# First attention: probabilities transposed in 64-row halves into two banks, one unit later, with the wait moved and the casts of x spread

## The chip, the cores and the metric

The kernel runs on one core of one Trainium2 chip. The metric is the time of one execution in device microseconds (us); three runs of the kernel before gave 1479.55, 1474.89 and 1477.64 us, median 1477.64 us.

## What is computed

The program is two layers of cross attention and mixture-of-experts on `x`, 32 blocks of 64 x 256. Only the first attention is touched by the change. It takes the layer-normalised `x`, block by block, as 256 tokens of 64 features, and the block of `ctx` likewise:

```python
xs = jnp.swapaxes(x, 1, 2)            # 256 queries x 64, x layer-normalised
cs = jnp.swapaxes(context, 1, 2)      # 256 keys x 64
q = xs @ W_q                          # 8 heads of 64
k, v = jnp.split(cs @ W_kv, 2, axis=-1)
attn = softmax(einsum('bhqd,bhkd->bhqk', q * 64 ** -0.5, k), axis=-1)
out = einsum('bhqk,bhkd->bhqd', attn, v)
out = out.transpose(0, 2, 1, 3).reshape(b, n, 512) @ W_out + b_out
x = x + jnp.swapaxes(out, 1, 2)
```

All of it is in float32. The rest (a router and experts, a second attention with 16 heads, a second set of experts) follows the first attention and is the same before and after.

## The kernel before

`first_attention` treats two blocks at a time, one in each half of the 128 partitions: a tile. There are 16 tiles, and 8 units in a tile; a unit is two heads of one block, 128 units in all. The order on each engine is written out by hand: a function `step(i, j)` for each engine lists what that engine does for several units that are at different stages, and `Turns.run` emits the first 16 steps, a hardware loop whose body is 16 steps, the last 16, and a few more steps that empty the pipeline. Engines meet through counting semaphores; each engine executes its list strictly in order.

For unit g the stages are these:

- `project` (TensorE, L399): 2 matmuls make the unit's projected queries in `ps_q[:, 0]`. ScalarE casts the high part (`keep_q_high`, L512), VectorE makes the rest (`part_q`, L563).
- `score` (TensorE, L422): 12 matmuls of 64 rows, in pairs on the upper and lower half of the array, into one of two buffers of `ps_s`. It waits for `exp_ready` of the unit two before, which frees its buffer.
- `maxima` (VectorE, L570), `exponents` (ScalarE, L519: four exponentials, each followed by a read-out of its row sums), `denominators` (VectorE, L589), `normalise` (GpSimd, L357).
- `turn_probs` (TensorE, L435): 8 transposes of 128 x 128 of the probabilities into `ps_pT`. `copy_turned` takes one bank of it out on ScalarE (L528) and one on VectorE (L577).
- `values` (TensorE, L448): 4 float32 matmuls (8 passes in the trace) of the transposed probabilities with the context into `ps_o`. `copy_heads` takes it out, on ScalarE for even units (L534) and on VectorE for odd ones (L583).
- once a tile: `turn_context` (TensorE, L409) and `copy_context` (ScalarE, L498) for the next tile; `keep_x_high` (ScalarE, L506), two casts of 64 rows of the next tile's x; `output` (TensorE, L463: 16 passes) and `update` (VectorE, L596).

In step j TensorE does `score(j)`, `turn_probs(j-3)`, `project(j+3)` and `values(j-4)`, ScalarE `keep_q_high(j+2)`, `exponents(j-1)`, `copy_turned(j-3)` and, in even steps, `copy_heads(j-4)`; VectorE `part_q(j+2)`, `maxima(j)`, `denominators(j-1)`, `copy_turned(j-3)` and, in odd steps, `copy_heads(j-4)`. So on VectorE a copy of the transposed probabilities stands behind the denominators, and these wait for the exponentials. The wait that guards `ps_pT` stands at the head of `turn_probs`:

```python
pe.wait_ge(probs_ready, g + 1)
wait(pe, turned_a, g)      # the unit before was copied out of ps_pT by ScalarE
wait(pe, turned_d, g)      # and by VectorE
```

In the trace's rows the tile `o_w` is the memory that holds `probs_T` and half of `heads` in this stage.

Of the kernel before, what the change touches and what calls it, by code (L numbers as in the profile page):

```python
# [13 lines left out]
P = 128  # L14
NB = 32
S = 64
D = 256
# [38 lines left out]
def wait(eng, sem, value):  # L56

    if isinstance(value, int) and value <= 0:
        return
    eng.wait_ge(sem, value)  # L60


class Turns:
# [7 lines left out]
    def exists(self, i, j):  # L71
        return not isinstance(i, int) or 0 <= self.body * i + j < self.steps
# [177 lines left out]
def first_attention(nc, ctx_in, ctx_tile, ctx_twice, ctx_loaded, x_all, stats, mean_var, rstd, ident, score_w, out_w, bias0, room, prefetch):  # L250
    with ExitStack() as ctx:
# [45 lines left out]
        out_done = s.sem("out_done")  # L297
        x_updated = s.sem("x_updated")

        turn = Turns(BODY0, STEPS0, 7)  # L300
        exists = turn.exists

        def tile_of(i, j):
            return 2 * i + j // UNITS

        with nc.Block() as block:
# [81 lines left out]
            def _(pe):  # L388
                def project(i, j):

                    t, g, k, b = tile_of(i, j), BODY0 * i + j, j // UNITS % 2, j % 2
                    pe.wait_ge(x_parted, 2 * t + b + 1)
                    wait(pe, q_ready, g)
                    if (j - 3) % UNITS == 7:
                        wait(pe, ctxT_ready, turn.at_most(tile_of(i, j - 3) + 2, TILES))
                    if (j - 9) % UNITS == UNITS - 1:
                        wait(pe, x_updated, tile_of(i, j - 9) + 1)
                    for part in range(2):
                        last = nc.tensor.matmul(ps_q[:, 0, :], score_w[:, j // 2 % 4, part, :], x_split[:, k, b, :],  # L399
                                                start=(part == 0), stop=(part == 1))  # L400
                    last.then_inc(q_done, 1)
# [22 lines left out]
                                                        ctx_split[own, k, b, cp, :], start=(n == 0), stop=(n == 2))  # L424
                    last.then_inc(scores_done, 1)

                def turn_probs(i, j):
                    g = BODY0 * i + j
                    pe.wait_ge(probs_ready, g + 1)
                    wait(pe, turned_a, g)  # L430
                    wait(pe, turned_d, g)
                    for r in range(2):
                        for kb in range(2):
                            for qb in range(2):
                                last = nc.tensor.transpose(ps_pT[:, r, kb, qb * P:(qb + 1) * P],  # L435
                                                           probs[:, j % 4, 2 * r + qb, kb * P:(kb + 1) * P], ident[:])
                    last.then_inc(turned, 1)

                def values(i, j):
# [14 lines left out]
                def output(i, j):  # L454

                    t = tile_of(i, j)
                    pe.wait_ge(heads_a, UNITS // 2 * (t + 1))
                    pe.wait_ge(heads_d, UNITS // 2 * (t + 1))
                    wait(pe, x_updated, t)
                    pe.wait_ge(q_ready, turn.at_most(BODY0 * i + j + 8, STEPS0))  # L460
                    for pr in range(4):
                        for b in range(2):
                            last = nc.tensor.matmul(ps_q[b * E0:(b + 1) * E0, 1, :], out_w[:, pr, :],  # L463
                                                    heads[j // UNITS % 2][:, b, pr, :], start=(pr == 0), stop=(pr == 3),
                                                    skip_group_check=True)
                    last.then_inc(out_done, 1)

                def step(i, j):
                    if exists(i, j):
                        score(i, j)  # L470
                    if exists(i, j - 3):
                        turn_probs(i, j - 3)
                    if j % UNITS == 6 and exists(i, j + UNITS):
                        turn_context(i, j + UNITS)
                    out_now = (j - 5) % UNITS == UNITS - 1 and exists(i, j - 5)
                    if exists(i, j + 3) and not out_now:
                        project(i, j + 3)
                    if exists(i, j - 4):
                        values(i, j - 4)
                    if out_now:  # L480
                        output(i, j - 5)
                        if exists(i, j + 3):
                            project(i, j + 3)

# [6 lines left out]
            def _(act):  # L491
                def copy_context(i, j):
                    t = tile_of(i, j)
                    act.wait_ge(ctxT_done, t + 1)

                    act.wait_ge(q_done, 1 if isinstance(t, int) and t == 0 else BODY0 * i + j - UNITS + 3)
# [3 lines left out]
                def keep_x_high(i, j):  # L500
# [3 lines left out]
                    for b in range(2):  # L504
                        r = slice(b * S, (b + 1) * S)
                        nc.scalar.copy(x_split[r, k, b, :], xn[r, k, :]).then_inc(x_high, 1)  # L506

                def keep_q_high(i, j):
                    g = BODY0 * i + j
# [14 lines left out]
                def copy_turned(i, j):  # L524
                    g = BODY0 * i + j
                    act.wait_ge(turned, g + 1)
                    wait(act, pv_done, g - 1)
                    nc.scalar.copy(probs_T[:, j % 2, 0], ps_pT[:, 0]).then_inc(turned_a, 1)  # L528
# [21 lines left out]
                keep_x_high(0, 0)  # L550
                copy_context(0, 0)
                for j in range(2):
                    keep_q_high(0, j)
# [3 lines left out]
            def _(dve):  # L557
# [15 lines left out]
                def copy_turned(i, j):  # L573
                    g = BODY0 * i + j
                    dve.wait_ge(turned, g + 1)
                    wait(dve, pv_done, g - 1)
                    nc.vector.tensor_copy(probs_T[:, j % 2, 1], ps_pT[:, 1]).then_inc(turned_d, 1)  # L577

                def copy_heads(i, j):
                    t, b = tile_of(i, j), j % 2  # L580
# [10 lines left out]
                def update(i, j):  # L591
                    t = tile_of(i, j)
                    dve.wait_ge(out_done, t + 1)

                    dve.wait_ge(q_high, turn.at_most(BODY0 * i + j + 9, STEPS0))
# [7 lines left out]
                    nc.vector.bn_stats(tile_stats(stats, t), x_all[:, t, :])  # L603

                def step(i, j):
                    if (j - 6) % UNITS == UNITS - 1 and exists(i, j - 6):
                        update(i, j - 6)
                    if exists(i, j + 2):
                        part_q(i, j + 2)
                    if (j - 7) % UNITS == UNITS - 1 and exists(i, j - 7):  # L610
                        take_stats(i, j - 7)
# [4 lines left out]
                    if exists(i, j - 3):  # L616
                        copy_turned(i, j - 3)
                    if j % 2 == 1 and exists(i, j - 4):
                        copy_heads(i, j - 4)

                for j in range(2):
                    part_q(0, j)
# [1473 lines left out]
```

## Time and profile before

| | |
|---|---|
| median of three runs | 1477.64 us |
| the profiled execution's own time | 1478.21 us |
| its span, first to last instruction | 1476.1 us |
| mean granted TensorE clock | 0.955 |
| TensorE matmuls busy, of the span | 1341.4 us (91%) |
| VectorE / ScalarE / GpSimd busy | 855.2 / 858.1 / 680.9 us |
| first attention, about 20 to 487 us: ScalarE exponentials with read-outs | 239.9 + 123.3 us |
| 1024 transposes of the probabilities (L435), matmuls busy | 140.6 us |

"Busy" is the time in which at least one instruction of the engine is under way; PE are TensorE's matmuls, PEld its weight loads, which overlap them, DVE is VectorE, ACT ScalarE, POOL GpSimd. In a timeline a row is a run of like instructions: its start, the time from the start of the first to the end of the last, and how many (x8). A matmul's row ends when its result has landed; the next one starts earlier.

### The profile page before, as it was taken

The page shows a single profiled execution, that of the slowest core. Times are in us where ns is not written, and L with a number is a line of the kernel's source. Part 1 is how long each engine was busy: PE and PEld are TensorE (multiplying, and loading weights), DVE is VectorE, ACT ScalarE, POOL GpSimd, SP SyncE. Part 2 cuts the span into 40 slices and gives each one's busy share as a digit, 9 for nine tenths or more (in the row PEclk, how much of TensorE's full clock was granted, in tenths as well). Part 3 has the DMA queues.
Part 4 walks back from the last instruction along what each step waited for, and adds up shares of the span by engine and source line. Part 5 has one row for each costly group of instructions (what it writes and reads, how often), then busy time and mean ns, then how long its engine had stood idle before and what let it go on. Part 6 is the DMA issues. An engine that isn't in the chain of part 4 may idle for free. (4 is left out here: it accounts for less than half of the span.)

```text
span 1476.1 us, 30724 instructions
## 1 busy us (share of the span) xinstructions
PE 1341.4 (91%) x9436; PEld 1120.7 (76%) x9436; DVE 855.2 (58%) x1835; ACT 858.1 (58%) x2830; POOL 680.9 (46%) x585
## 2 busy tenths in 40 slices
PE   3999999999999689890799999999999975899998
PEld 2777777777777678670588888888888865899998
DVE  3777777777777555126556666566665634444444
ACT  2888878888888323232566666666666643433332
POOL 2777677677676140006556566466565532300000
PEclk9999999999999679995999999999999995899999
DMA  8500000000000231112000000000000003000000
GB/s 245 151 13 23 11 11 21 11 11 21 11 12 2 87 128 42 50 57 79 8 5 5 7 4 4 4 4 7 4 4 1 1 0 118 4 11 11 11 11 12
DMA packets 41132, 44.92 MB, mean 30 GB/s; under 512 B 4368, under 2 KB 38647, under 8 KB 40816
## 3 DMA queue, kind: packets, MB, share of 16 engines
q1 hardware_dynamic: 39536, 40.04, 8.8%
q0 software_dynamic: 1536, 4.13, 0.9%
q8 instruction: 32, 0.52, 0.1%
q14 instruction: 28, 0.23, 0.1%
HBM read 35.83 MB, written 8.39 MB: 30 GB/s over the span
## 5 line engine op out<-in xcount | busy, mean ns | idle before, releaser
L357 POOL TENSOR_TENSOR probs<-probs,rden 128x1024 f32<-128x1024 f32 x128 | 242.4, 1894 | 125.8 <-DVE rden L589 122.8
L519 ACT ACTIVATE probs<-ps_s,neg_max 128x256 f32<-128x256 f32 x512 | 239.9, 509 | 0.4
L1348 POOL TENSOR_TENSOR a_cos<-a_cos,a_sin 128x512 f32<-128x512 f32 x96 | 124.5, 1297 | 96.2 <-DVE a_sin L1601 96.2
L570 DVE TENSOR_REDUCE neg_max<-ps_s 128x4 f32<-128x1024 f32 x128 | 155.5, 1215 | 5.8 <-PE ps_s L422 4.2
L435 PE MATMUL ps_pT<-ident,probs 128*128 128x128 f32 x1024 | 140.6, 281 | 0.5 <-DVE o_w L577 0.5
L448 PE MATMUL ps_o<-o_w,ctx_T 128*64 128x256 f32 x1024 | 138.8, 392 | 0.6 <-ACT heads L534 0.6
L1531 ACT ACTIVATE a_probs<-a_ps_s,a_neg_max 128x128 f32<-128x128 f32 x256 | 90.4, 365 | 82.2 <-DVE a_neg_max L1608 82.2
L422 PEld LDWEIGHTS ps_s<-ctx_split,q_split 64*128 64x128 f32 x1536 | 101.4, 189 | 47.6 <-issue 43.1
L422 PE MATMUL ps_s<-ctx_split,q_split 64*128 64x256 f32 x1536 | 127.5, 299 | 2.4 <-ACT probs L519 1.5
L435 PEld LDWEIGHTS ps_pT<-ident,probs 128*128 128x128 f32 x1024 | 110.5, 141 | 18.6 <-issue 1.9
L1454 PE MATMUL a_ps_y<-o_w,a_heads 128*128 128x256 f32 x512 | 121.4, 380 | 2.9 <-ACT a_heads L1539 2.9
L519 ACT ACTIVATION_READ_ACCUMULATOR probs<-ps_s,neg_max 128x1 f32 x512 | 123.3, 241 | 0.0
L1358 POOL TENSOR_TENSOR a_probs<-a_probs,a_rden 128x512 f32<-128x512 f32 x64 | 66.6, 1040 | 116.2 <-DVE a_rden L1614 116.1
L1454 PEld LDWEIGHTS a_ps_y<-o_w,a_heads 128*128 128x128 f32 x512 | 96.6, 189 | 19.9 <-ACT a_heads L1539 4.8
L1351 POOL TENSOR_TENSOR a_cos<-a_cos,a_inv_rms 128x512 f32<-128x512 f32 x96 | 99.8, 1040 | 7.5
L563 DVE TENSOR_TENSOR q_split<-ps_q,q_split 128x256 fp32r<-128x256 f32 x128 | 53.5, 418 | 75.0 <-ACT q_split L512 74.9
L448 PEld LDWEIGHTS ps_o<-o_w,ctx_T 128*64 128x64 f32 x1024 | 62.2, 136 | 37.2 <-issue 3.5
L1608 DVE TENSOR_REDUCE a_neg_max<-a_ps_s 128x4 f32<-128x512 f32 x64 | 43.9, 686 | 78.8 <-PE a_ps_s L1424 78.8
L1827 PE MATMUL e_ps_h<-gu_high,e_xT_high 128*128 128x352 f32 x256 | 87.6, 342 | 0.9 <-DVE e_xT_low L1915 0.9
L577 DVE COPY o_w<-ps_pT 128x512 f32<-128x512 f32 x128 | 85.7, 670 | 2.3 <-PE ps_pT L435 2.3
L1925 DVE SCALAR_TENSOR_TENSOR e_hid<-e_act_g,combine,e_ps_h 128x176 f32<-128x176 f32 x128 | 50.8, 397 | 58.6 <-ACT e_act_g L1880 50.9
L528 ACT COPY o_w<-ps_pT 128x512 f32<-128x512 f32 x128 | 78.7, 615 | 8.4 <-PE ps_pT L435 8.0
(260 smaller groups left out, 3405.0 us busy)
## 6 DMA issues: line engine op xcount, KB each, us to landing
w<-L_ffn_W SPq DMA_DIRECT2D x4, 1408.0 KB, 11.7
ctx_twice<-ctx SPq DMA_DIRECT2D x32, 128.0 KB, 2.7
x_all<-x SPq DMA_DIRECT2D x4, 512.0 KB, 5.6
ctx_tile<-ctx SPq DMA_DIRECT2D x16, 128.0 KB, 2.0
w<-L_ffn_W SPq DMA_DIRECT2D x2, 1024.0 KB, 15.2
expert_rows<-zero SPq DMA_DIRECT2D x16, 128.0 KB, 5.6
o_w<-L_xattn_wo SPq DMA_DIRECT2D x2, 1024.0 KB, 8.7
q_w<-L_xattn_wq SPq DMA_DIRECT2D x1, 2048.0 KB, 7.8
```

Source lines behind the costliest of these rows:

```text
L357: nc.gpsimd.tensor_tensor(p3, p3, rden[:, j % 4, :].unsqueeze(2).to_broadcast([P, 4, D]), ALU.mult).then_inc(probs_ready, 1)
L422: last = nc.tensor.matmul(ps_s[:, j % 2, 2 * r + qb, :], q_split[own, j % 4, qp, qb * P:(qb + 1) * P], ctx_split[own, k, b, cp, :], start= ...
L435: last = nc.tensor.transpose(ps_pT[:, r, kb, qb * P:(qb + 1) * P], probs[:, j % 4, 2 * r + qb, kb * P:(kb + 1) * P], ident[:])
L448: last = nc.tensor.matmul(ps_o[r * E0:(r + 1) * E0, :], ctx_T[:, k, kb, b * E0:(b + 1) * E0], probs_T[:, j % 2, r, kb, :], start=(kb == 0) ...
L519: last = nc.scalar.activation(probs[:, j % 4, c, :], ps_s[:, j % 2, c, :], ACT.Exp, bias=neg_max[:, j % 4, c:c + 1], scale=1.0, accum_out= ...
L570: nc.vector.tensor_reduce(neg_max[:, j % 4, :], ps_s[:, j % 2], AX.X, ALU.max, negate=True).then_inc(max_ready, 1)
L577: nc.vector.tensor_copy(probs_T[:, j % 2, 1], ps_pT[:, 1]).then_inc(turned_d, 1)
L1348: nc.gpsimd.tensor_tensor(turned_cos[:, n], turned_cos[:, n], turned_sin[:, n], ALU.add).then_inc(summed_up, 1)
L1351: nc.gpsimd.tensor_tensor(turned_cos[:, n], turned_cos[:, n], inv_rms[:, 2 * (j % 2) + n, :].unsqueeze(2).to_broadcast([P, HG, DH]), ALU.m ...
L1454: last = nc.tensor.matmul(ps_y[:, 0:D], heads[:, j % 2, h].rearrange("p b s -> p (b s)"), o_w[:, HG * g + h, :], start=(g == 0 and h == 0) ...
L1531: last = nc.scalar.activation(probs[:, m, a, :], ps_s[:, a, :], ACT.Exp, bias=neg_max[:, m, a:a + 1], scale=1.0, accum_out=den[:, m, a:a + 1])
L1827: last = nc.tensor.matmul(ps_h[j % 4][:, 0:2 * HID1], xT[r][:, k, c, :], gu_parts[w][:, c, j % E, :], start=(m == 0), stop=(m == 5))
```

## The change

The transposes take 64 rows of the probabilities at a time, 16 instead of 8; the upper halves go to one bank of `ps_pT`, the lower halves to the other. `probs_T` keeps its layout: `halves_T` is a view of it in which the two copies write runs of 64. Transposes, `values`, `output` and what follows them stand one unit later in every list (j-4, j-5, j-6 for j-3, j-4, j-5), and the numbers in the waits follow. The wait that guards the transposes is a function of its own, `probs_to_turn`, and stands ahead of `score`. `turn_context` stands one step later, `copy_context` at the head of the step after it. Of the two casts in `keep_x_high` one is done in step 2 of a tile and one in step 3.

```diff
+        halves_T = probs_T.rearrange("p u r k n -> p u (r k n)").rearrange("p u (c a n) -> p u a c n", a=2, n=S)
...
-        ps_pT = s.ps("ps_pT", [P, 2, 2, D])
+        ps_pT = s.ps("ps_pT", [P, 2, 8, S])
...
-        turn = Turns(BODY0, STEPS0, 7)
+        turn = Turns(BODY0, STEPS0, 8)
...
-                def turn_probs(i, j):
+                def probs_to_turn(i, j):
                     g = BODY0 * i + j
                     pe.wait_ge(probs_ready, g + 1)
                     wait(pe, turned_a, g)
                     wait(pe, turned_d, g)
+
+                def turn_probs(i, j):
                     for r in range(2):
                         for kb in range(2):
                             for qb in range(2):
-                                last = nc.tensor.transpose(ps_pT[:, r, kb, qb * P:(qb + 1) * P],
-                                                           probs[:, j % 4, 2 * r + qb, kb * P:(kb + 1) * P], ident[:])
+                                for half in range(2):
+                                    own = slice(half * S, (half + 1) * S)
+                                    last = nc.tensor.transpose(ps_pT[:, half, 4 * r + 2 * kb + qb, :],
+                                                               probs[own, j % 4, 2 * r + qb, kb * P:(kb + 1) * P],
+                                                               ident[own, own])
                     last.then_inc(turned, 1)
...
                 def step(i, j):
+                    if exists(i, j - 4):
+                        probs_to_turn(i, j - 4)
                     if exists(i, j):
                         score(i, j)
-                    if exists(i, j - 3):
-                        turn_probs(i, j - 3)
-                    if j % UNITS == 6 and exists(i, j + UNITS):
+                    if exists(i, j - 4):
+                        turn_probs(i, j - 4)
+                    if j % UNITS == 7 and exists(i, j + UNITS):
                         turn_context(i, j + UNITS)
...
-                    if exists(i, j - 4):
-                        values(i, j - 4)
+                    if exists(i, j - 5):
+                        values(i, j - 5)
...
-                    if j % UNITS == 7 and exists(i, j + UNITS):
-                        copy_context(i, j + UNITS)
+                    if j % UNITS == 0 and exists(i, j) and not (isinstance(i, int) and BODY0 * i + j == 0):
+                        copy_context(i, j)
...
-                    if exists(i, j - 3):
-                        copy_turned(i, j - 3)
-                    if j % 2 == 0 and exists(i, j - 4):
-                        copy_heads(i, j - 4)
-                    if j % UNITS == 2 and exists(i, j + UNITS - 2):
-                        keep_x_high(i, j + UNITS - 2)
+                    if exists(i, j - 4):
+                        copy_turned(i, j - 4)
+                    if j % 2 == 1 and exists(i, j - 5):
+                        copy_heads(i, j - 5)
+                    for b in range(2):
+                        if j % UNITS == 2 + b and exists(i, j + UNITS - 2 - b):
+                            keep_x_high(i, j + UNITS - 2 - b, b)
```

TensorE, one step and the head of the next, with the semaphores that each first instruction waits for. Before:

```order
L422 MATMUL ps_s<-ctx_split,q_split 128x256 [waits exp_ready,ctx_parted,q_ready]
L422 MATMUL ps_s<-ctx_split,q_split 128x256 x11
L435 MATMUL ps_pT<-ident,probs 128x128 [waits turned_copied_by_dve,turned_copied_by_act,probs_ready]
L435 MATMUL ps_pT<-ident,probs 128x128 x7
L399 MATMUL ps_q<-x_split,score_w 128x256 [waits q_ready,x_parted]
L399 MATMUL ps_q<-x_split,score_w 128x256
L448 MATMUL ps_o<-o_w,ctx_T 64x256 [waits ctxT_ready,heads_copied_by_act,turned_copied_by_dve,turned_copied_by_act]
L448 MATMUL ps_o<-o_w,ctx_T 64x256 x3
```

and now:

```order
L423 MATMUL ps_s<-ctx_split,q_split 128x256 [waits q_ready,ctx_parted,turned_copied_by_dve,exp_ready,turned_copied_by_act,probs_ready]
L423 MATMUL ps_s<-ctx_split,q_split 128x256 x11
L440 MATMUL ps_pT<-ident,probs 128x64 x16
L400 MATMUL ps_q<-x_split,score_w 128x256 [waits q_ready,x_parted]
L400 MATMUL ps_q<-x_split,score_w 128x256
L454 MATMUL ps_o<-o_w,ctx_T 64x256 [waits ctxT_ready,heads_copied_by_act,turned_copied_by_dve,turned_copied_by_act]
L454 MATMUL ps_o<-o_w,ctx_T 64x256 x3
```

The two copies of the unit before and the probabilities are now waited for ahead of the scores, and nothing is waited for between the scores and the transposes.

ScalarE, steps 2 and 3 of a tile in the hardware loop. Before:

```order
L528 COPY o_w<-ps_pT 128x512 [waits pv_done,probs_turned]
L534 COPY heads<-ps_o 128x256 [waits out_done,pv_done]
L502 REGISTER_ALU
L60 REGISTER_ALU [waits xn_ready]
L506 CAST x_split<-xn 64x256 [waits q_done]
L506 CAST x_split<-xn 64x256
L510 REGISTER_ALU
L512 CAST q_split<-ps_q 128x256 [waits scores_done,q_done]
```

and now:

```order
L535 COPY o_w<-ps_pT 128x8x64 [waits pv_done,probs_turned]
L510 REGISTER_ALU
L60 REGISTER_ALU [waits xn_ready]
L513 CAST x_split<-xn 64x256 [waits q_done]
L517 REGISTER_ALU
L519 CAST q_split<-ps_q 128x256 [waits scores_done,q_done]
L526 ACTIVATE probs,den<-ps_s,neg_max 128x256 [waits probs_turned,max_ready]
L526 ACTIVATE probs,den<-ps_s,neg_max 128x256 x3
L535 COPY o_w<-ps_pT 128x8x64 [waits pv_done,probs_turned]
L541 COPY heads<-ps_o 128x256 [waits out_done,pv_done]
L513 CAST x_split<-xn 64x256 [waits q_done,xn_ready]
L517 REGISTER_ALU
```

The copy of the heads moved from the even steps to the odd ones; of the two casts that stood behind it one still does, and one stands in the step before, which has no such copy.

## Rows read from the trace of the kernel before

**Rows 1.** Busy time by stretch: us PE, PEld, DVE, ACT, POOL, granted clock, DMA.

```profile
60.00:470.00 410.00, 407.17 (x3764) 299.05 (x3764) 294.31 (x555) 344.13 (x1270) 291.65 (x229) 1.00 0.04 13
```

**Rows 2.** Timeline of PE, 100 to 132 us, the scores: start, us, engine, line, operation.

```profile
102.28 0.97 PE L422 MATMUL ps_s<-ctx_split,q_split 64*128 64x256 f32 x12
105.45 0.98 PE L422 MATMUL ps_s<-ctx_split,q_split 64*128 64x256 f32 x12
108.86 0.97 PE L422 MATMUL ps_s<-ctx_split,q_split 64*128 64x256 f32 x12
...
121.58 0.97 PE L422 MATMUL ps_s<-ctx_split,q_split 64*128 64x256 f32 x12
125.30 0.97 PE L422 MATMUL ps_s<-ctx_split,q_split 64*128 64x256 f32 x12
...
130.40 0.98 PE L422 MATMUL ps_s<-ctx_split,q_split 64*128 64x256 f32 x12
```

**Rows 3.** Timeline, 279 to 300 us: TensorE from one unit's values to the next but one score.

```profile
282.92 1.08 PE L448 MATMUL ps_o<-o_w,ctx_T 128*64 128x256 f32 x8
...
283.93 0.77 PEld L422 LDWEIGHTS ps_s<-ctx_split,q_split 64*128 64x128 f32 x12 [0.38 <-issue]
...
284.83 0.86 PEld L435 LDWEIGHTS ps_pT<-ident,probs 128*128 128x128 f32 x8
...
285.68 0.48 PE L399 MATMUL ps_q<-x_split,score_w 128*128 128x256 f32 x2
...
286.10 1.08 PE L448 MATMUL ps_o<-o_w,ctx_T 128*64 128x256 f32 x8
...
287.11 0.98 PE L422 MATMUL ps_s<-ctx_split,q_split 64*128 64x256 f32 x12
```

**Rows 4.** Timeline, 9 us: 32 matmuls on 64 x 64 corners of the array.

```profile
9.44 0.94 PEld L161 LDWEIGHTS ps_a<-wT 64*64 64x64 f32 x32 [1.24 <-DVE wT L177]
```

**Rows 5.** Timeline, 6 and 40 us: weight loads of transposes, of 64 and 128 rows.

```profile
6.84 1.35 PEld L155 LDWEIGHTS ps_t<-ident,w_in 64*128 64x128 f32 x12 [6.84 <-DMA bias<-L_xattn_b_out]
...
40.81 1.56 PEld L435 LDWEIGHTS ps_pT<-ident,probs 128*128 128x128 f32 x8 [0.22 <-issue]
```

**Rows 6.** Busy time at 500 us; timelines of weight loads at 500 and 725 us.

```profile
500.00:520.00 20.00, 11.62 (x70) 11.44 (x69) 12.46 (x29) 6.78 (x14) 5.90 (x7) 0.50 0.14 49
...
500.37 0.98 PEld L715 LDWEIGHTS ps_l_f<-gate_w,xT_f 128*128 128x128 f32 x4
...
724.88 0.97 PEld L1419 LDWEIGHTS a_ps_s<-kv_w,q_w 128*128 128x128 f32 x8
```

**Rows 7.** Timeline, 284 to 287 us: ScalarE and VectorE behind the values of rows 3.

```profile
284.05 0.37 ACT L534 COPY o_w<-ps_o 128x256 f32<-128x256 f32 x1 [0.55 <-PE ps_o L448]
...
284.31 0.38 ACT L512 CAST q_split<-ps_q 128x256 fp32r<-128x256 f32 x1
...
284.58 0.49 ACT L519 ACTIVATE probs<-ps_s,neg_max 128x256 f32<-128x256 f32 x1
...
286.29 0.23 ACT L519 ACTIVATION_READ_ACCUMULATOR probs<-ps_s,neg_max 128x1 f32 x1
...
286.56 0.18 DVE L589 RECIPROCAL rden<-den 128x4 f32<-128x4 f32 x1 [0.28 <-ACT probs L519]
...
286.65 0.67 DVE L577 COPY o_w<-ps_pT 128x512 f32<-128x512 f32 x1
```

**Rows 8.** Timeline, 475 to 477 us: TensorE taken up again after a VectorE copy.

```profile
475.61 0.67 DVE L577 COPY o_w<-ps_pT 128x512 f32<-128x512 f32 x1
...
476.39 0.86 PEld L435 LDWEIGHTS ps_pT<-ident,probs 128*128 128x128 f32 x8 [0.67 <-issue]
```

**Rows 9.** Timeline, 295 to 299 us: the step with the output matmuls.

```profile
295.93 1.08 PE L448 MATMUL ps_o<-o_w,ctx_T 128*64 128x256 f32 x8
...
298.67 0.51 PE L399 MATMUL ps_q<-x_split,score_w 128*128 128x256 f32 x2
```

**Rows 10.** Timeline, 290 us: the casts of x, of the next tile.

```profile
290.68 0.83 ACT L506 CAST x_split<-xn 64x256 fp32r<-64x256 f32 x2
```

More of the change, by code:

```diff
@@ L393, in project @@
                     wait(pe, q_ready, g)
[L394 to L397, printed above, removed]
+                    if (j - 4) % UNITS == 7:
+                        wait(pe, ctxT_ready, turn.at_most(tile_of(i, j - 4) + 2, TILES))
+                    if (j - 10) % UNITS == UNITS - 1:
+                        wait(pe, x_updated, tile_of(i, j - 10) + 1)
                     for part in range(2):
@@ L459, in output @@
                     wait(pe, x_updated, t)
-                    pe.wait_ge(q_ready, turn.at_most(BODY0 * i + j + 8, STEPS0))
+                    pe.wait_ge(q_ready, turn.at_most(BODY0 * i + j + 9, STEPS0))
                     for pr in range(4):
@@ L468, in step @@
                 def step(i, j):
+                    if exists(i, j - 4):
+                        probs_to_turn(i, j - 4)
                     if exists(i, j):
                         score(i, j)
[L471 to L473 removed]
+                    if exists(i, j - 4):
+                        turn_probs(i, j - 4)
+                    if j % UNITS == 7 and exists(i, j + UNITS):
                         turn_context(i, j + UNITS)
[L475 removed]
+                    out_now = (j - 6) % UNITS == UNITS - 1 and exists(i, j - 6)
                     if exists(i, j + 3) and not out_now:
                         project(i, j + 3)
[L478 to L479 removed]
+                    if exists(i, j - 5):
+                        values(i, j - 5)
                     if out_now:
[L481 removed]
+                        output(i, j - 6)
                         if exists(i, j + 3):
@@ L494, in copy_context, with keep_x_high @@
                     act.wait_ge(ctxT_done, t + 1)
-                    act.wait_ge(q_done, 1 if isinstance(t, int) and t == 0 else BODY0 * i + j - UNITS + 3)
+                    act.wait_ge(q_done, 1 if isinstance(t, int) and t == 0 else BODY0 * i + j + 3)
                     wait(act, pv_done, UNITS * (t - 1))
                     nc.scalar.copy(ctx_T[:, j // UNITS % 2].rearrange("p k c -> p (k c)"), ps_q[:, 1, :]).then_inc(ctxT_ready, 1)
-                def keep_x_high(i, j):
+                def keep_x_high(i, j, b):
                     t, k = tile_of(i, j), j // UNITS % 2
@@ L503, in keep_x_high @@
                     wait(act, q_done, UNITS * (t - 1))
-                    for b in range(2):
-                        r = slice(b * S, (b + 1) * S)
-                        nc.scalar.copy(x_split[r, k, b, :], xn[r, k, :]).then_inc(x_high, 1)
+                    r = slice(b * S, (b + 1) * S)
+                    nc.scalar.copy(x_split[r, k, b, :], xn[r, k, :]).then_inc(x_high, 1)
                 def keep_q_high(i, j):
@@ L527, in copy_turned @@
                     wait(act, pv_done, g - 1)
-                    nc.scalar.copy(probs_T[:, j % 2, 0], ps_pT[:, 0]).then_inc(turned_a, 1)
+                    nc.scalar.copy(halves_T[:, j % 2, 0], ps_pT[:, 0]).then_inc(turned_a, 1)
                 def copy_heads(i, j):
@@ L542, in step @@
                         exponents(i, j - 1)
-                    if exists(i, j - 3):
-                        copy_turned(i, j - 3)
-                    if j % 2 == 0 and exists(i, j - 4):
-                        copy_heads(i, j - 4)
-                    if j % UNITS == 2 and exists(i, j + UNITS - 2):
-                        keep_x_high(i, j + UNITS - 2)
-                keep_x_high(0, 0)
+                    if exists(i, j - 4):
[5 more added lines that the diff above has]
+                            keep_x_high(i, j + UNITS - 2 - b, b)
+                for b in range(2):
+                    keep_x_high(0, 0, b)
                 copy_context(0, 0)
@@ L576, in copy_turned @@
                     wait(dve, pv_done, g - 1)
-                    nc.vector.tensor_copy(probs_T[:, j % 2, 1], ps_pT[:, 1]).then_inc(turned_d, 1)
+                    nc.vector.tensor_copy(halves_T[:, j % 2, 1], ps_pT[:, 1]).then_inc(turned_d, 1)
                 def copy_heads(i, j):
@@ L593, in update @@
                     dve.wait_ge(out_done, t + 1)
-                    dve.wait_ge(q_high, turn.at_most(BODY0 * i + j + 9, STEPS0))
+                    dve.wait_ge(q_high, turn.at_most(BODY0 * i + j + 10, STEPS0))
                     nc.vector.scalar_tensor_tensor(x_all[:, t, :], ps_q[:, 1, :], bias0[:, 0:1], x_all[:, t, :],
@@ L605, in step @@
                 def step(i, j):
-                    if (j - 6) % UNITS == UNITS - 1 and exists(i, j - 6):
-                        update(i, j - 6)
+                    if (j - 7) % UNITS == UNITS - 1 and exists(i, j - 7):
+                        update(i, j - 7)
                     if exists(i, j + 2):
                         part_q(i, j + 2)
-                    if (j - 7) % UNITS == UNITS - 1 and exists(i, j - 7):
-                        take_stats(i, j - 7)
+                    if (j - 8) % UNITS == UNITS - 1 and exists(i, j - 8):
+                        take_stats(i, j - 8)
                     if exists(i, j):
@@ L615, in step @@
                         denominators(i, j - 1)
[L616 to L619, printed above, removed]
+                    if exists(i, j - 4):
+                        copy_turned(i, j - 4)
+                    if j % 2 == 0 and exists(i, j - 5):
+                        copy_heads(i, j - 5)
                 for j in range(2):
```

## The prediction

> **What bounds the kernel now.** I read the busy times of the first attention first. From 60 to 470 us TensorE's matmuls are under way for 407.2 of 410 us, at a granted clock of 1.00, and ScalarE for 344 [rows 1]. So TensorE sets the pace, and the next limit, ScalarE, is not far away. The timeline of the scores gives the pace itself [rows 2]. From 102.28 to 130.40 us is one tile of 8 units, 28.12 us, and there are 16 tiles. A plain step takes 3.18 us; the step with the context transposes 3.41 (105.45 to 108.86), the one in which ScalarE casts x 3.72 (121.58 to 125.30), the one with the output matmuls 5.10 (125.30 to 130.40). Inside a plain step [rows 3] the scores take 0.90 us (283.93 to 284.83), the transposes 0.85, the projection 0.42 and the values 1.01. Nothing waits there.
>
> Last I read what ScalarE and VectorE do between a unit's values and the score two steps on, because the wait that the change moves stands in front of that score. The values end at 284.00 [rows 3]. ScalarE, which stands there in its list, copies the heads 0.05 later, then casts q, then starts the exponentials at 284.58; their last read-out ends at 286.52. VectorE's reciprocal starts 0.04 after that, and 0.09 later its copy of the transposed probabilities, which ends at 287.32 [rows 7]. The score started at 287.11 [rows 3]: it needed the exponentials only. With the changed list it must wait for that copy too.
>
> **What the change costs and gives, part by part.** The sum is made against the profiled execution's 1478.2 us, which is 0.6 above the median of the runs.
>
> *Halves.* The 12 score loads of 64 rows span 0.77 us, one lasting about 0.19, so six pairs start 0.116 apart, 0.70 in all; two halves of the array do work side by side. Of the 0.90 us up to the transposes 0.20 are left for the change from the 64-row shape to 128 rows [rows 3]. On 64 x 64 corners 32 loads began within about 0.75 us, 0.023 each, so issuing 16 halves (0.37 us) is not the limit [rows 4]. The half itself: 12 transposes of 64 rows at 6.84 us came every 0.103 us ((1.35 - 0.22) / 11), and 8 of 128 rows at 40.81 every 0.19 ((1.56 - 0.23) / 7) [rows 5]; the latter, later, every 0.103 ((0.86 - 0.14) / 7) [rows 3]. So the early rows ran at about half speed (the profile's clock column still says 1.00 there, the durations do not), and a half costs 0.54 of a whole: 0.056 us. Serially 16 of them are 0.90 us, in pairs 0.45. I take the pairs, because the score loads show them; the bounds are 0.37 and 0.90. The change of shape now stands behind the transposes instead of ahead of them, so I add its 0.20 there (bounds: 0 and 0.40 in all). Scores to projection: 0.70 + 0.45 + 0.20 = 1.35 us instead of 1.75; scores' start to values' end 1.35 + 0.42 + 1.08 = 2.85; a step in which nothing waits 2.78.
>
> Does the load of the weights allow 0.056? At a granted clock of 0.50 (1.2 GHz), plain loads came every 0.217 us ((0.98 - 0.33) / 3), at 1.00 every 0.111 or less ((0.97 - 0.19) / 7) [rows 6]. So a load's cost falls with the clock, and the 0.103 of the early 64-row loads should too. The Trainium skill says otherwise (TensorE: Matmul & The Clock Gate, LDWEIGHTS (loading the stationary operand)): a load takes its columns divided by 1.2, in ns, however few rows it has. By that rule a pair of 128-column halves cannot come faster than 107 ns, and eight pairs take 0.86 us. The rows of loads at two clocks speak against it, but none of them is a transpose at full clock, so it stays as a rival.
>
> *The moved wait.* From the values' end to the score after next: 0.05 to the heads, 0.26 to q, 0.27 to the exponentials, 1.94 to their end, 0.04 and 0.09 to the copy, 0.67 for it [rows 7], and 0.11 until TensorE goes on (a copy that ended at 476.28, a load at 476.39 [rows 8]): 3.43 us. Only every second step has a ScalarE copy of heads, so two steps cost 2.85 + 3.43 = 6.28 us, against 6.36 now and 5.56 if nothing waited. The wait gives back 0.72 of the 0.80 that two steps of transposes save. Queued behind it on TensorE are the scores, the transposes, the projection and the values; ScalarE's next copy of heads waits for those values, so the loop closes on itself. Bounds of the price: 0 (the copy is always in time) and 0.72 + 0.2 per pair, if TensorE resumes as late as after a change of shape.
>
> *One unit later.* No engine gets more work. The buffers of `probs` (4) are freed a unit later, behind transposes that end before the maxima of the same step do. Emptying the pipeline takes one more turn of transposes and values, about 0.65 + 1.03 = 1.7 us.
>
> *Casts and context.* Two casts take 0.83 us [rows 10]. Today both stand behind a copy of heads and hold up TensorE by 0.54 a tile. Now one of them, 0.42, is in the loop above; the other, in a step without heads, can delay the exponentials there by at most 0.42, and I take 0.2. The copy of the context, like the heads some 0.26, stands behind a copy of heads as well, and its transposes cost TensorE 0.23 as now. SyncE's loads and GpSimd's products keep their places; GpSimd is busy 292 of 410 us [rows 1], so it has room in a step that gets a little shorter.
>
> *A tile.* Three ordinary pairs 18.84. The pair with the output: scores and transposes 1.35, from the values to the projection behind the output 2.74, that projection 0.51 [rows 9], then the loop without heads and q (0.05 + 0.27 + 1.94 + 0.04 + 0.09 + 0.67 + 0.11 = 3.17): 7.77. With 0.26, 0.42, 0.2 and 0.23 it is 27.72 us, 0.40 less than now. Sixteen tiles: -6.4, and 1.7 for the end: **-4.7**. That makes 1473.5 on the profiled execution, 1472.9 against the median. Its own range, by the bounds of shape change, restart and pairs: 1460 to 1484.
>
> **The rivals.** *The halves do not overlap, or their loads set the pace.* Place: between scores and projection. If 16 halves cost 0.90 us, each pair of steps is 0.45 longer, a tile 29.52, and the kernel takes 1.40 x 16 + 1.7 = 24 us more: about 1502. If eight pairs at 0.103 us cost 0.82, it is 19 more: 1497. (The skill's rule above, with 0.86 us, would give much the same.) It decides from small amounts: -4.7 us is 0.07 us per group of transposes, so a pair of halves that costs 0.065 us instead of 0.056 already ends the gain, because the wait has eaten the rest. For it: no row shows transposes in two halves of the array. Against it: scores do overlap.
>
> *The moved wait costs nothing.* If the copies come before the values end, TensorE alone sets the pace: 8 x 2.78 + 1.92 for the output + 0.23, and some 0.5 for what ScalarE inserts, 24.9 a tile, and 1428 in all. Against it: in the rows the score started 0.21 us before the copy ended, and ScalarE and VectorE do nothing in that stretch that the change takes away.
>
> *Something costs more than these rows say* (the strided copies, a second change of shape): slower than the first rival, beyond 1503.
>
> **How the numbers follow.** I give the forecast 0.66, the overlapping that fails 0.20, the free wait 0.09, the last 0.05. A measurement of this kernel can tell about 0.3%, 4.4 us, from no change, and the forecast lies just at that edge: of its 0.66 I count 0.37 as faster, 0.25 as same, 0.04 as slower. Faster: 0.37 + 0.09 = 0.46. Same: 0.25 + 0.01 of the first rival = 0.26. Slower: 0.04 + 0.19 + 0.05 = 0.28. The range reaches from the forecast's lower end, a little widened, to the first rival's 1502: 1458 to 1503.
>
> **What would show it.** In the changed profile: the loads of 16 halves span about 0.5 us (rival: 0.9 or more); TensorE idle ahead of the scores, released by VectorE's copy of `ps_pT`, some 0.7 us in every second step; steps alternating near 2.8 to 3.0 and 3.3 to 3.5; a tile of 27.7 us; no step of 3.72. The prediction is wrong if the scores are released by something else, or if the idle time is missing.

## The result and the profile after

The changed kernel takes **1486.65 us** (median of 5 runs, 1484.44 to 1489.29), against 1477.64 (1474.89 to 1479.55): the ratio is 1.0062, 95% interval 1.0043 to 1.0081. It is slower by 9.0 us, where 4.7 less were forecast. The profiled execution took 1484.46 us, its span is 1482.3, and the granted clock of the first attention is still 1.00.

The busy time from 60 to 470 us (columns of [rows 1]) shows that the pace has another owner:

```profile
60.00:470.00 410.00, 361.36 (x4592) 262.63 (x4592) 288.99 (x542) 337.59 (x1242) 287.34 (x225) 1.00 0.04 13
```

TensorE was idle for 3 of these 410 us before; now it is for 49. The waits from 100 to 450 us (us in total, how many, longest) name the place, the scores:

```profile
PEld ps_s L423 <- issue: 75.8, 85, 1.4
...
PE ps_s L423 <- ACT o_w L535: 17.4, 20, 0.9
PE ps_s L423 <- issue: 17.3, 53, 0.5
...
PE ps_s L423 <- DVE o_w L586: 4.6, 5, 0.9
```

"Issue" means that the profile shows no releaser. The timeline does. Here are two steps, from one score to the score after next (start, duration, and in brackets the idle time ahead):

```profile
289.04 0.80 PEld L423 LDWEIGHTS ps_s<-ctx_split,q_split 64*128 64x128 f32 x12 [1.17 <-issue]
...
289.75 0.64 PEld L440 LDWEIGHTS ps_pT<-ident,probs 64*128 64x128 f32 x16
...
290.08 1.23 DVE L579 TENSOR_REDUCE neg_max<-ps_s 128x4 f32<-128x1024 f32 x1 [0.56 <-PE ps_s L423]
...
290.46 0.51 PE L400 MATMUL ps_q<-x_split,score_w 128*128 128x256 f32 x2
...
290.90 1.08 PE L454 MATMUL ps_o<-o_w,ctx_T 128*64 128x256 f32 x8
...
291.31 0.66 DVE L586 COPY o_w<-ps_pT 128x512 f32<-128x512 f32 x1
...
292.03 0.37 ACT L541 COPY o_w<-ps_o 128x256 f32<-128x256 f32 x1 [0.87 <-PE ps_o L454]
...
292.14 0.80 PEld L423 LDWEIGHTS ps_s<-ctx_split,q_split 64*128 64x128 f32 x12 [0.62 <-issue]
...
292.30 0.38 ACT L519 CAST q_split<-ps_q 128x256 fp32r<-128x256 f32 x1
...
292.56 0.49 ACT L526 ACTIVATE probs<-ps_s,neg_max 128x256 f32<-128x256 f32 x1
...
294.28 0.23 ACT L526 ACTIVATION_READ_ACCUMULATOR probs<-ps_s,neg_max 128x1 f32 x1
...
294.55 0.18 DVE L598 RECIPROCAL rden<-den 128x4 f32<-128x4 f32 x1
...
294.64 0.67 DVE L586 COPY o_w<-ps_pT 128x512 f32<-128x512 f32 x1
...
295.49 0.80 PEld L423 LDWEIGHTS ps_s<-ctx_split,q_split 64*128 64x128 f32 x12 [0.86 <-issue]
```

Read it with [rows 3, 7]. The 16 loads of half transposes span 0.64 us, so they come every (0.64 - 0.14) / 15 = 0.033 us, a **pair every 0.066**. From the scores' loads to the transposes pass 0.71 us, from there to the projection 0.71. Values end at 291.98; heads, q, exponentials, reciprocal and VectorE's copy follow, and that copy ends at 295.31. TensorE's score comes **0.18 later**. This pair of steps takes 6.45 us (289.04 to 295.49), 6.36 before.

The shorter step, 3.10, is ruled by the moved wait too: VectorE takes the maxima of the new scores (290.08 to 291.31) ahead of its copy in its list, the copy ends at 291.97, and the next score starts 0.17 after that. Four more steps of this tile are 3.15, 3.98, 4.60 and 3.41; a tile, counted from 282.14, is 28.49 us where before all were 28.12 [rows 2].

Every second tile takes 29.21, though, and this is new: before, no two tiles differ by more than 0.02 us. The slow one begins where the hardware loop, whose body is two tiles, turns:

```profile
140.70 0.37 ACT L541 COPY heads<-ps_o 128x256 f32<-128x256 f32 x1 [1.04 <-PE ps_o L454]
...
140.96 0.77 PEld L423 LDWEIGHTS ps_s<-ctx_split,q_split 64*128 64x128 f32 x12 [0.76 <-issue]
...
141.28 0.37 ACT L506 COPY ctx_T<-ps_q 128x256 f32<-128x256 f32 x1 [0.21 <-issue]
```

The score starts 0.26 behind the copy of heads, and ScalarE is idle for 0.21 between two copies. In the middle of a loop body the same place reads:

```profile
285.25 0.80 PEld L423 LDWEIGHTS ps_s<-ctx_split,q_split 64*128 64x128 f32 x12 [0.45 <-issue]
...
285.30 0.37 ACT L541 COPY o_w<-ps_o 128x256 f32<-128x256 f32 x1 [1.04 <-PE ps_o L454]
...
285.57 0.38 ACT L506 COPY ctx_T<-ps_q 128x256 f32<-128x256 f32 x1
```

The records of line 82, the loop, show what lies between the two copies on ScalarE. The copy of heads is the last instruction of the body and waits for the values; the branch of the loop begins 0.07 behind its start (140.77), and the first instruction behind the branch starts at 141.04. On TensorE the branch comes early enough (138.82). There the score starts 0.49 behind the end of VectorE's copy (140.47) instead of 0.18 (285.07 to 285.25): at the turn the trace has three instructions with waits between the two, in the middle of a body one.

From the first score to the last output the first attention takes 463.7 us (30.81 to 494.54), before 454.3 (30.76 to 485.03): 9.5 more. The profiled span grew by 6.2 only, because the rest of the kernel took 3.3 less; why was not pursued.

### The profile page after: what moved, and what is told of

Read it like the earlier page. It is cut to its first block and busy times, and to the rows that moved or that the text cites. A ratio compares the mean times of both kernels' runs of the same rounds, so it can differ in the third digit from the quotient of the medians.

```text
span 1482.3 us, 32899 instructions
## 1 busy us (share of the span) xinstructions
PE 1296.3 (87%) x10460; PEld 1084.5 (73%) x10460; DVE 857.0 (58%) x1835; ACT 859.0 (58%) x2830; POOL 681.4 (46%) x585
## 5 line engine op out<-in xcount | busy, mean ns | idle before, releaser
L526 ACT ACTIVATION_READ_ACCUMULATOR probs<-ps_s,neg_max 128x1 f32 x512 | 120.2, 235 | 0.0
L440 PE MATMUL ps_pT<-ident,probs 64*128 64x64 f32 x2048 | 87.2, 222 | 1.5 <-DVE o_w L586 1.5
L440 PEld LDWEIGHTS ps_pT<-ident,probs 64*128 64x128 f32 x2048 | 81.8, 139 | 3.1 <-issue 2.7
L1600 DVE TENSOR_REDUCE a_mean_sq<-a_square 128x4 f32<-128x512 f32 x96 | 65.8, 685 | 30.5 <-ACT a_square L1511 29.0
```

The lines of the kernel that those rows point to most:

```text
L440: last = nc.tensor.transpose(ps_pT[:, half, 4 * r + 2 * kb + qb, :], probs[own, j % 4, 2 * r + qb, kb * P:(kb + 1) * P], ident[own, own])
L526: last = nc.scalar.activation(probs[:, j % 4, c, :], ps_s[:, j % 2, c, :], ACT.Exp, bias=neg_max[:, j % 4, c:c + 1], scale=1.0, accum_out= ...
```

## The experiments

Times are medians with the range of the runs; ratios are to the kernel before on the same chip (1477.9 to 1478.7 us there), with their 95% interval. My theory going in: the moved wait costs what the halves give, and the halves themselves are a gain.

**1. The wait back behind the scores, the rest as changed.** A small product that the transposes overwrite carries it.

```diff
-                    if exists(i, j - 4):
-                        probs_to_turn(i, j - 4)
                     if exists(i, j):
                         score(i, j)
                     if exists(i, j - 4):
+                        probs_to_turn(i, j - 4)
                         turn_probs(i, j - 4)
...
+                    nc.tensor.matmul(ps_pT[:, 0, 0, :], score_w[0:E0, 0, 0, :], score_w[0:E0, 0, 0, 0:S], start=True, stop=True)
```

> The changed kernel with the wait for the two copies and the probabilities put back behind the scores; a small matmul of 64 rows and 64 columns into ps_pT, overwritten at once, stands ahead of the transposes and carries it (at most 0.1 us a unit). Theory, the moved wait eats the gain of the halves: a plain step is set by TensorE again, 0.71 + 0.71 + 0.42 + 1.01 = 2.85 us, a tile about 26 us instead of the 28.5 and 29.2 of the change, and the kernel falls to 1435 to 1455 us. Rival, the halves do not pay (they delay what stands next to them, or the later unit does harm): 1475 to 1490 us, as the change.

Measured: 1447.28 us (1445.59 to 1448.07), ratio 0.9796 [0.9765, 0.9826]. Busy times from 60 to 440 us:

```profile
60.00:440.00 380.00, 371.60 (x4796) 275.50 (x4798) 290.72 (x552) 339.73 (x1269) 292.31 (x227) 1.00 0.05 14
```

TensorE is idle for 8 of 380 us, and a plain step takes 2.92. **The moved wait costs 39.4 us** (1486.65 - 1447.28), and by as much more as the small product takes. The halves cost about the same here as in the change: 16 loads in 0.68 us, there in 0.64. Tiles still alternate, 26.02 and 26.47 us, although the wait ahead of the scores is gone. ScalarE's gap at a turn of the loop is there as in the change:

```profile
132.20 0.37 ACT L541 COPY heads<-ps_o 128x256 f32<-128x256 f32 x1 [0.77 <-PE ps_o L455]
132.78 0.37 ACT L506 COPY ctx_T<-ps_q 128x256 f32<-128x256 f32 x1 [0.21 <-issue]
```

**2. The halves alone, in the kernel before** (with the same small product; no later unit, no spread casts).

```diff
...
+        ps_pT = s.ps("ps_pT", [P, 2, 8, S])
...
+                                for half in range(2):
+                                    own = slice(half * S, (half + 1) * S)
+                                    last = nc.tensor.transpose(ps_pT[:, half, 4 * r + 2 * kb + qb, :],
+                                                               probs[own, j % 4, 2 * r + qb, kb * P:(kb + 1) * P],
+                                                               ident[own, own])
...
```

> The kernel before with the 64-row halves into two banks and the same small matmul, and nothing else: wait, order and casts as before. Theory: the halves are worth 0.33 us a step, less the loop through ScalarE behind the two casts of x; a tile of 26.1 to 26.6 us, 1440 to 1460 us. Rival, the halves need the later unit to pay, because the probabilities come too late for the transposes: 1465 us or more, with TensorE idle ahead of the transposes behind GpSimd's product.

Measured: 1448.49 us (1446.34 to 1450.72), 0.9808 [0.9775, 0.9841]. So halves are worth 29 us by themselves, and tiles do not alternate (26.3 to 26.4 us).

**3. The change with whole transposes** (moved wait, later unit and spread casts stay; the shapes are those of before).

```diff
...
-                                for half in range(2):
-                                    own = slice(half * S, (half + 1) * S)
...
+                                last = nc.tensor.transpose(ps_pT[:, r, kb, qb * P:(qb + 1) * P],
+                                                           probs[:, j % 4, 2 * r + qb, kb * P:(kb + 1) * P], ident[:])
...
```

> The changed kernel with whole transposes of 128 rows, two banks as before, the wait ahead of the scores, one unit later, casts spread. Theory: the wait alone costs what it costs in the change and there is no gain to set against it: pairs of steps near 3.2 and 3.5, 4 us in steps with a cast, a tile of 29.5 to 30 us, 1500 to 1512 us. Rival, the halves are the harm: 1470 to 1480 us, as the kernel before or better for the spread casts.

Measured: 1512.68 us (1511.02 to 1513.5), 1.0239 [1.0207, 1.027]. Against the change, halves give 26 us even behind the moved wait. Slow and fast tiles alternate here too.

**4. The halves one after another**: the eight of one half of the array, then the eight of the other.

```diff
+                    for half in range(2):
                         for r in range(2):
                             for kb in range(2):
                                 for qb in range(2):
-                                    for half in range(2):
```

> The changed kernel with the 8 upper halves first and the 8 lower halves behind them, so that no two that follow each other stand on different halves of the array. Theory, pairs overlap: the 16 loads, 0.63 us in the change, take 0.9 to 1.0, each step gets 0.25 to 0.4 longer, 1505 to 1530 us. Rival, they did not overlap in the change (0.033 us is what one costs): nothing changes, 1480 to 1490 us.

Measured: 1506.68 us (1504.73 to 1512.24), 1.0214 [1.0176, 1.0253]. The weight loads:

```profile
300.83 0.80 PEld L423 LDWEIGHTS ps_s<-ctx_split,q_split 64*128 64x128 f32 x12 [1.09 <-issue]
301.54 0.92 PEld L440 LDWEIGHTS ps_pT<-ident,probs 64*128 64x128 f32 x16
302.53 0.30 PEld L400 LDWEIGHTS ps_q<-x_split,score_w 128*128 128x128 f32 x2
```

In turn a half takes (0.92 - 0.14) / 15 = **0.052 us**. Alternating ones come every 0.033: they overlap, but not fully. In the change the halves alternate between the two banks of `ps_pT` as well, and here they do not; no run tells the two apart. This run is what my first rival would have looked like, priced at 1502.

**5. VectorE's copy ahead of its reciprocal.**

```diff
+                    if exists(i, j - 4):
+                        copy_turned(i, j - 4)
                     if exists(i, j - 1):
                         denominators(i, j - 1)
-                    if exists(i, j - 4):
-                        copy_turned(i, j - 4)
```

> The changed kernel with VectorE's copy of the transposed probabilities ahead of the denominators in its list, so that it no longer waits for the exponentials; the wait stays ahead of the scores. Theory, the moved wait is long because VectorE's copy stands behind the exponentials: the score is released by ScalarE's copy instead, which ends some 0.3 us sooner, and the short steps lose some 0.1; 1.0 us a tile, 1465 to 1475 us. Rival, ScalarE's copy alone decides already, or the delay lies in TensorE's restart: 1482 to 1490 us.

Measured: 1467.01 us (1463.28 to 1468.92), 0.992 [0.9901, 0.9938]. The timeline behind the exponentials:

```profile
304.53 0.68 DVE L586 COPY o_w<-ps_pT 128x512 f32<-128x512 f32 x1
...
304.63 0.62 ACT L535 COPY o_w<-ps_pT 128x512 f32<-128x512 f32 x1
...
305.13 0.17 DVE L598 RECIPROCAL rden<-den 128x4 f32<-128x4 f32 x1
...
305.56 0.98 PE L423 MATMUL ps_s<-ctx_split,q_split 64*128 64x256 f32 x12 [0.43 <-ACT o_w L535]
```

The score is released by ScalarE's copy now, which ends at 305.25, 0.31 ahead of the score's matmul. One reordering on VectorE moves the kernel by 19.6 us: the chain through VectorE's copy set the pace of the change.

**6. The change with both casts of x in one step**, as before.

```diff
-                    for b in range(2):
-                        if j % UNITS == 2 + b and exists(i, j + UNITS - 2 - b):
-                            keep_x_high(i, j + UNITS - 2 - b, b)
+                    if j % UNITS == 2 and exists(i, j + UNITS - 2):
+                        keep_x_high(i, j + UNITS - 2)
...
```

> The changed kernel with both casts of x in step 2 of a tile again, which has no copy of heads behind which they would stand now. Theory: the cast of step 3 lies in the loop from the values to the score after next (0.3 to 0.4 us a tile), and both casts in step 2 cost less than that: 0.2 to 0.4 us a tile less, 1479 to 1485 us. Rival, spreading helps as in the kernel before: 1488 to 1493 us.

Measured: 1479.49 us (1476.74 to 1482.13), 1.0011 [1.0003, 1.002]. In the change, spreading costs 7 us: two steps of 3.54 and 3.10 became 3.11 and 4.02.

**7. The spread casts alone, in the kernel before** (the lines of 6 the other way round).

> The kernel before with the casts of x in steps 2 and 3, and nothing else. Theory: the 0.51 us by which the step with the casts is longer goes nearly whole, because TensorE has no other wait there: 7 us less, 1468 to 1473 us. Rival: the stall only moves to the next step, 1475 to 1479 us.

Measured: 1469.6 us (1467.75 to 1471.1), 0.9948 [0.9935, 0.996]. The step of 3.69 becomes 3.18, 8 us in all. The same edit has the other sign where ScalarE is in the chain that sets the pace.

**8. Halves and spread casts in the kernel before**, neither moved wait nor later unit (2 and 7 together).

> The kernel before with the halves (and the small matmul that carries the wait) and with the casts spread; wait and units as before. Theory: 1448 us of the halves alone, less 0.3 to 0.45 us a tile: 1440 to 1445 us, the fastest of all, and the later unit is worth nothing. Rival, the later unit is worth something: slower than the 1447 us of the change with the wait put back.

Measured: **1437.18 us** (1435.9 to 1437.91), 0.9723 [0.9711, 0.9736]. The weight loads:

```profile
301.78 0.77 PEld L423 LDWEIGHTS ps_s<-ctx_split,q_split 64*128 64x128 f32 x12
302.48 0.19 PEld L433 LDWEIGHTS ps_pT<-score_w 64*128 64x128 f32 x1
302.49 0.69 PEld L439 LDWEIGHTS ps_pT<-ident,probs 64*128 64x128 f32 x16
```

Experiment 1 differs from it by the later unit alone (with the context's transposes and copy, which moved with it): that one is a loss of 10.1 us (the step of the casts takes 3.39 there and 3.02 here, and its tiles alternate).

**9. As 8, with the wait ahead of the last pair of scores** in place of the small product.

```diff
+                            if qb == 1 and n == 2 and exists(i, j - 3):
+                                probs_to_turn(i, j - 3)
...
```

> The kernel before with halves and spread casts as in the fastest run so far, but without the small matmul: the wait for the copies and the probabilities stands ahead of the last pair of scores. Theory: the copies end in time for it in all steps but few, since that pair starts 0.6 us behind the first; TensorE saves the small matmul, 0.05 to 0.07 us a unit, 6 to 9 us: 1428 to 1432 us. Rival: the wait is late for that pair and delays the maxima by it, and with them the exponentials: 1440 us or more.

Measured: 1440.53 us (1439.68 to 1441.24), 0.9749 [0.9732, 0.9766]. A miss: it is 3.4 us slower than 8, and 1.8 of them lie between the first score and the last. So the small product seems to cost less than a wait that is now and then late for the last pair, although the two intervals just touch. Where it is late, the trace shows how TensorE goes on:

```profile
273.03 0.68 DVE L588 COPY o_w<-ps_pT 128x512 f32<-128x512 f32 x1
...
273.82 0.21 PEld L425 LDWEIGHTS ps_s<-ctx_split,q_split 64*128 64x128 f32 x2
```

The last pair of scores, of 64 rows, starts 0.11 us behind the end of the copy (273.71). Here the waits for the copies and the probabilities stand right ahead of it; in the change the score's own three waits stand in between.

**10. The change with the hardware loop written out.**

```diff
...
-        turn = Turns(BODY0, STEPS0, 8)
+        turn = Turns(BODY0, STEPS0, 8, STEPS0 // BODY0 - 1)
...
```

> The changed kernel with the hardware loop of the first attention written out: the same steps in the same order on every engine, and no turn of a loop in the first attention's 16 tiles (SyncE's loop, which loads the context, stays). Theory (in every second tile the turn of the loop finds TensorE and ScalarE each with a wait as the first instruction behind it, and that costs 0.72 us per turn): all tiles take the 28.49 us of those without a turn, the six steps of 3.35 to 3.43 us ahead of a turn and the 4.05 behind it become 3.11 and 3.8, and the kernel gains 6 x 0.72 = 4.3 us: 1482.3 +-2. Rival (the alternation comes from the two buffers of the tiles, xn, x_split and the context, or from the loads of the context, and not from the loop): tiles still alternate by 0.7 us, 1486.6 +-1.5. A second rival (code that is not repeated must be fetched, and that costs time somewhere): slower than 1487.

Measured: 1481.68 us (1479.56 to 1488.23, 12 runs), 1.0032 [1.0018, 1.0046]. The place of the turn at 140.96, in this run:

```profile
142.82 0.80 PEld L424 LDWEIGHTS ps_s<-ctx_split,q_split 64*128 64x128 f32 x12 [0.45 <-issue]
...
142.88 0.37 ACT L542 COPY heads<-ps_o 128x256 f32<-128x256 f32 x1 [1.04 <-PE ps_o L455]
143.15 0.38 ACT L507 COPY ctx_T<-ps_q 128x256 f32<-128x256 f32 x1
```

Both gaps are gone, and no tile is slower for standing behind a turn: the 12 tiles from step 16 to step 112 take 342.2 us instead of 345.7. That is 3.5 us for five turns; the branch behind the sixth body is not taken. The median lies where it was expected, but in part by luck. From the first score to the last this run saves 0.9 us only (449.8 against 450.8), because its first tile is 2.3 us longer and there are single stalls that the loop had not (1.5 us at 46 us, in the first tile, 0.4 at 143 and at 435). They were not pursued, and the second rival, that longer code costs time of its own, is not excluded. Where the rest of the 5.0 us between the medians comes from is open; the two intervals just touch.

**11. Experiment 8 with the loop written out.**

> The fastest version so far (the kernel before with halves, the small product and spread casts, 1437.18 us) with the hardware loop of the first attention written out. Theory (a turn of the loop costs nothing where no wait stands first behind it, as all its tiles take the same time): 1437.2 +-1.5, within 0.2%. Rival (each turn costs something everywhere, hidden in the tiles of both kinds): 1 to 4 us less. Third: fetching the longer code costs time, slower than 1439.

Measured: 1434.94 us (1434.14 to 1439.42), 0.9721 [0.97, 0.9742]. From the first score to the last it takes 404.06 us, as 8 does (404.07), but its first tile is 0.35 longer; the 12 tiles from step 16 to step 112 take 307.27 us, in 8 they take 307.67. So the turns cost some 0.4 us together there. The median falls into the rival's range and not the theory's, though the ratio to the kernel before is that of 8; whether the kernel as a whole gains 2 us is not settled. The theory's reason does not hold as it stands: in 8, too, waits stand first behind the turn on TensorE and ScalarE. What differs on ScalarE is that its branch comes early, at 130.01, 1.5 us ahead of the first cast behind it (131.54).

## Why the prediction was wrong

The sign was wrong; the range (1458 to 1503) held the time.

- *What bounds the kernel*: right. TensorE set the pace, and an edit that shortens its steps alone (2) gives 29 us.
- **The step that failed is the sum**: two of its terms were mis-sized, the pair of halves and the restart, and a third, the turn of the loop, stood at nothing. The mechanism, a gain on TensorE that a loop through ScalarE and VectorE takes back, is the one that the runs show. The three come to 3.8, 4.5 and 4.0 us; the first two alone turn -4.7 into a loss of 3.6. That the range held the time is luck in part, since its upper end was priced for halves that do not overlap.
- *Halves*: **mis-sized.** A half in turn costs 0.052 us, close to my 0.056. I let the two halves of a pair overlap fully; pairs come every 0.066. Eight pairs with the change of shape took 0.71 us and not 0.65, which makes 3.8 us in 64 pairs of steps; from the scores' start to the values' end it is 2.94 (289.04 to 291.98), not 2.85. The prediction itself had put the turning point at 0.065 a pair and gave that side a chance of 0.20 only, as if it needed the halves not to overlap at all. They overlap: 4, where they don't, is 20 us slower. By the Trainium skill (TensorE: Matmul & The Clock Gate, LDWEIGHTS (loading the stationary operand)) a load takes its columns divided by 1.2, in ns, which for 128 columns makes an estimate of 107 ns. These loads do not keep to it: the rows say 0.052 us for a half and 0.066 for a pair.
- *The moved wait*: right in mechanism and link by link, but for one link. From the values' end to the score after next it takes 3.51 us, against 3.43. What is off is **the restart**, 0.18 us behind the copy instead of the 0.11 of [rows 8], 4.5 us in 64 pairs. The shape of what follows is not the reason: a score of 64 rows goes on after 0.11 as well (9). In [rows 8] and in 9 the wait for the copies is followed by the work itself; in the change three waits of the score stand behind it, and the trace has one more wait, 0.05 us long, between the copy's end and the score (292.07 to 292.12). No run moved these waits alone. 5 shows that the chain is the one that I named, 1 that without it the change would be 1447.
- A pair of steps comes to 2.94 + 3.51 = 6.45, not 6.28. All four pairs of a tile were forecast too short: 6.90, 6.45, 7.13 and 8.01 against 6.77 (6.28 with 0.26 for the context and 0.23 for its transposes), 6.28, 6.90 (6.28 with 0.42 and 0.2) and 7.77. That is 0.77 a tile, 12.3 us for 16: 8.3 from the two terms above, the rest from small differences in other links.
- *One unit later*, "no engine gets more work": true and beside the point. At the end it cost 1.1 us (12.97 from last score to last output, 11.88 before), where I had 1.7. What I missed is **the turn of the loop**: five turns at 0.72 us and the entry into the loop at some 0.4 make 4.0 us (the expectation of 10 counted six turns). It belongs to this term, because the copies of heads and of the context come to stand on both sides of the turn by it, and tiles alternate in 1 without the moved wait. In 10 no tile is slower behind a turn. Without the moved wait the later unit costs 10 us (1 against 8).
- *Casts and context*: the price of a cast in ScalarE's chain, 0.42, was right in kind. I compared it with nothing, though: by 6 the spread loses 7 us here, which the prediction had not said.
- Together 12.3 + 4.0 - 0.6 turn the forecast's -4.7 into +11.0, against 9.5 in the rows of the first attention and 9.0 between the medians. The rest of the difference is in the first and last tile, whose steps I had priced like the others.
- *The moved wait costs nothing* (1428) did not come: it costs 39.4 us (1).

Of the four parts of the change, two are gains by themselves. From before to the change, in the order of the runs: spread casts -8.0 (7), halves -32.4 (8), the later unit +10.1 (1), the moved wait +39.4.

## What to carry to other kernels

When a wait is moved ahead of other work, write down the loop that then closes through the other engines, link by link, and put into it the restart, with each wait that stands behind the one that ends last, and every list whose last instruction ahead of a loop's turn has to wait: a saving on the engine that set the pace ends where that loop begins. When the sum of large opposite terms is small, give the other side its chance from the tolerance of each term, not from the rival's mechanism. And price each part of a bundle alone: here two of four parts make a kernel that is 2.8% faster, and the four together one that is slower.

## What the runs showed of the hardware

- Half transposes of 64 rows in the two halves of the array overlap in part: every 0.033 us alternating, every 0.052 in turn (4; alternating halves change banks too). Sixteen of them take 0.64 us, eight whole ones 0.86 [rows 3].
- Behind a copy that it waited for, TensorE goes on 0.11 us after the copy's end where no other wait stands in between (a transpose of 128 rows in [rows 8], a score of 64 rows in 9), 0.17 to 0.18 where the trace has one instruction with a wait (291.97 to 292.14, 295.31 to 295.49), and 0.49 where it has three (140.47 to 140.96, at a turn of the loop). That the waits are the reason is read from these places; no run changed their number alone.
- At a turn of the hardware loop ScalarE takes 0.27 us from the start of the branch to the first instruction behind it (140.77 to 141.04; in 1, 132.27 to 132.54). It is idle for 0.21 where the copy ahead of the branch had to wait. Where the branch comes early, as in 8, five turns cost some 0.4 us together (307.67 us looped, 307.27 written out in 11).
